# Products with B for two states at a time in an eight-core selective-scan layer

**Trace summary.** One profiled execution on the slowest core, in us unless ns is written; L12 is line 12 of the kernel. 1 busy time (PEld: TensorE's weight loads), 2 busy tenths in 40 slices (PEclk: granted clock), 3 DMA queues, 4 the chain that ended last, 5 costly groups with the idle time before them and its releaser, 6 DMA issues.

```text
span 4171.0 us, 55393 instructions; the slowest of 8 cores (4145.9 to 4171.0 us)
## 1 busy us (share of the span) xinstructions
PE 2831.5 (68%) x11792; PEld 1085.7 (26%) x11792; DVE 3623.2 (87%) x3739; ACT 2508.0 (60%) x3339; POOL 2656.9 (64%) x2383
## 2 busy tenths in 40 slices
PE   2556748367475357466678796866669777796969
PEld 1212213022021113022223242322224333342424
DVE  3259998799999899999999999999999999999931
ACT  2477876767868476857464555556755464655632
POOL 1047676566766676766778777776778787565610
PEclk7777869578587569587689897988779888897989
DMA  9543556644545735643635344633344536354545
GB/s 168 137 114 123 156 146 178 177 124 147 153 145 152 164 118 164 184 130 109 208 96 178 101 146 159 197 127 114 106 138 154 168 111 198 110 148 141 158 133 160
DMA packets 256615, 608.95 MB, mean 146 GB/s; under 512 B 25088, under 2 KB 128096, under 8 KB 248096
## 3 DMA queue, kind: packets, MB, share of 16 engines
q1 hardware_dynamic: 245584, 579.51, 45.1%
q0 software_dynamic: 10704, 25.90, 4.2%
HBM read 498.82 MB, written 140.77 MB: 153 GB/s over the span
## 4 chain that ended last, share of the span: by engine, by line
PE 30%; issue 24%; DVE 20%; ACT 13%; DMA 6%; POOL 2%; SPq 2%; DVEq 1%; ACTq 0%; POOLq 0%
DVE b_h L1305 11%; PE ps_w L1549 9%; ACT ps_dA L958 5%; DVE r_bt L1267 4%; PE ps_w L1563 4%; PE ps_w L1523 3%; PE ps_y L1594 3%; PE ps_w L1464 3%; PE ps_w L1458 3%; POOL r_tmp L1669 2%; DMA r_w<-wout_bf 2%; ACT b_u L859 1%; ACT b_s L863 1%; DMA r_w<-wmod 1%; ACT b_s L838 1%
## 5 line engine op out<-in xcount | busy, mean ns | idle before, releaser
L1669 POOL TENSOR_TENSOR r_tmp<-b_h,b_C 128x1024 bf16<-128x1024 f32 (+1 forms) x1280 | 2224.2, 1738 | 966.6 <-DVE r_bt L1267 896.1
L1305 DVE TENSOR_TENSOR_SCAN b_h<-ps_dA,st_h,r_bt 128x1024 f32<-128x1024 f32 (+1 forms) x1280 | 2450.3, 1914 | 85.8 <-ACT ps_dA L958 63.2
L958 ACT ACTIVATE ps_dA<-r_g,c_A 128x1024 f32<-128x1024 bf16 (+1 forms) x1280 | 1206.9, 944 | 755.0 <-DVE b_h L1305 747.2
L1594 PE MATMUL ps_y<-r_tmp,c_eye 128*128 128x512 bf16 x2048 | 795.1, 457 | 761.5 <-POOL r_tmp L1669 635.2
L1267 DVE TENSOR_TENSOR r_bt<-r_g,b_B 128x1024 bf16<-128x1024 bf16 (+1 forms) x1280 | 751.0, 587 | 5.6 <-DMA r_g<-g_hbm 5.1
L1665 POOL COPY st_h<-b_h 128x1 f32<-128x1 f32 x1024 | 392.8, 384 | 339.8 <-DVE b_h L1305 250.4
L1594 PEld LDWEIGHTS ps_y<-r_tmp,c_eye 128*128 128x128 bf16 x2048 | 182.0, 101 | 1215.6 <-issue 1111.0
L1549 PE MATMUL ps_w<-b_t,r_w 128*128 128x512 bf16 x2048 | 484.0, 387 | 18.1 <-ACT b_t L909 18.1
L1563 PE MATMUL ps_w<-b_u,r_w 128*128 128x512 bf16 x2048 | 476.3, 382 | 0.0
L1458 PE MATMUL ps_w<-b_u,r_w 128*128 128x512 bf16 x896 | 236.0, 411 | 78.6 <-DVE b_s L1146 74.5
L1549 PEld LDWEIGHTS ps_w<-b_t,r_w 128*128 128x128 bf16 x2048 | 202.9, 99 | 270.8 <-issue 40.4
(11 more groups left out here) (184 smaller groups left out, 2730.0 us busy)
## 6 DMA issues: line engine op xcount, KB each, us to landing
r_w<-w2q_bf SPq DMA_DIRECT2D x144, 512.0 KB, 4.4
r_w<-win_bf SPq DMA_DIRECT2D x112, 640.0 KB, 4.7
r_w<-w1q_bf SPq DMA_DIRECT2D x128, 512.0 KB, 4.0
r_g<-g_hbm SPq DMA_DIRECT2D x48, 1024.0 KB, 6.5
g_hbm<-b_u SPq DMA_DIRECT2D x128, 256.0 KB, 2.5
r_w<-wout_bf SPq DMA_DIRECT2D x64, 512.0 KB, 4.4
b_u<-xs SPq DMA_DIRECT2D x32, 512.0 KB, 7.1
g_hbm<-b_u SPq DMA_DIRECT2D x32, 512.0 KB, 4.1
```

The costliest lines, as they stand in the source:

```text
L958: act.activation(ps_dA[u % 2][:, 0:t], r_g[j % 2][:, 0:t], AF.Exp, scale=c_A[:, g * NS + n:g * NS + n + 1]).then_inc(s_dA, 1)
L1305: dve.tensor_tensor_scan(r_h[u % 3][:, 0:t], ps_dA[u % 2][:, 0:t], r_bt[u % 3][:, 0:t], st_h[:, col:col + 1], op0=OP.mult, op1=OP.add).the ...
L1594: mm = pe.matmul(ps_y[:, hh * 512:(hh + 1) * 512], c_eye[:], r_tmp[v % 4][:, hh * 512:(hh + 1) * 512], start=(n == 0), stop=False)
L1669: pool.tensor_tensor(r_tmp[v % 4][:, 0:t], r_h[v % 3][:, 0:t], b_C16[:, o:o + t], OP.mult).then_inc(s_tmp, 1)
```

**Starting point.**

| what | value |
|---|---|
| times of three runs | 4162.87, 4333.41, 4347.16 us |
| span of the profiled execution | 4171.0 us |
| cores in that execution | 4145.9 to 4171.0 us, granted clock 0.800 to 0.807 |
| VectorE busy | 3623.2 us (87%) |
| GpSimd busy | 2656.9 us (64%) |
| ScalarE busy | 2508.0 us (60%) |
| TensorE busy | 2831.5 us (68%) |

**Reference program.**

```python
def step(h, inp):
    u_t, dt_t, B_t, C_t = inp
    dA = jnp.exp(dt_t[:, :, None] * A)
    h = dA * h + (dt_t * u_t)[:, :, None] * B_t[:, None, :]
    y = jnp.einsum('bdn,bn->bd', h, C_t)
    return (h, y)
```

**Patch.** In the three chunks of 1024 tokens a unit is still one state, but `inject` runs for every second unit only and writes two neighbouring tiles of `b_bt` (now four) with one instruction over 128 x 2 x 1024, the factor from `r_g` broadcast over the two. In the two chunks of 512 a unit is now a pair of states: two exps into the halves of a `ps_dA` tile, one product with B over 2 x 512, two scans into the halves of `r_h`, one product with C over 2 x 512. There are 16 x 16 x 3 + 16 x 8 x 2 = 1024 units. GpSimd copies the last columns of two states with one instruction, ahead of each second product in the chunks of 1024. `r_tmp` has three tiles instead of four. The steps of the other phases are spread over the new units, so that a unit of a short chunk has two where it had one; the gate's product with `r_yg` on VectorE moves one unit earlier and stands ahead of the other phases' steps.

```diff
@@ -31,8 +31,48 @@
 HT = HID // 128
 EPS = 1e-5
 PAIR = 2 * FT * 128 + 4 * 128
-NU = NCH * G * NS
-GU = G * NS
+PER = [SS // _t for _t in LENGTH]
+UNITS = [(_c, _g, _m * PER[_c]) for _c in range(NCH) for _g in range(G) for _m in range(NS // PER[_c])]
+NU = len(UNITS)
+NG = NCH * G
+GROUP_AT = [UNITS.index((_j // G, _j % G, 0)) for _j in range(NG)] + [NU]
+CHUNK_AT = [GROUP_AT[_c * G] for _c in range(NCH)] + [NU]
+GROUP_OF = [_c * G + _g for _c, _g, _n in UNITS] + [NG] * 8
+
+
+def turn(u):
+
+    return GROUP_OF[u], u - GROUP_AT[GROUP_OF[u]]
+
+
+def unit_of(c, g, n):
+    return GROUP_AT[c * G + g] + n // PER[c]
+
+
+DECAYS = [0]
+for _c, _g, _n in UNITS:
+    DECAYS.append(DECAYS[-1] + PER[_c])
+
+
+INJECTS = []
+for _u, (_c, _g, _n) in enumerate(UNITS):
+    INJECTS.append((INJECTS[-1] if _u else 0) + (PER[_c] == 2 or _u % 2 == 0))
+
+
+COPY_BEHIND, COPIES = [], []
+_l = 0
+for _u, (_c, _g, _n) in enumerate(UNITS):
+    COPY_BEHIND.append(_c < NCH - 1 and (PER[_c] == 2 or _u % 2 == 1))
+    _l += COPY_BEHIND[-1]
+    COPIES.append(_l if COPY_BEHIND[-1] or _c == NCH - 1 else _l + 1)
+
+
+def state_column(c, g, n):
+
+    k = g * NS + n
+    if c >= 1 and PER[c - 1] == 1 and unit_of(c - 1, g, n - n % 2) % 3 == 2:
+        return k + 1 if k % 2 == 0 else k - 1
+    return k
 
 
 XD = 112
...
@@ -61,7 +101,7 @@
     [("in", 1), ("in", 2), ("in", 3), ("in", 4), ("mod", 1), ("in", 5), ("in", 6), ("rs", 0), ("out", 0),
      ("out", 1), ("out", 2), ("in", 7), ("out", 3), ("out", 4)])
 BACK = [("out", 5), ("out", 6)]
-BACK_FIRST = 4 * GU + 10
+BACK_FIRST = CHUNK_AT[NCH - 1] + 5
 EPILOGUE = [("out", 7)]
 ORDER = []
 for _p, _i in EARLY + FRONT + steps_of(BACK + EPILOGUE):
...
@@ -75,11 +115,12 @@
 
 
 BESIDE = []
-for _u in range(GU):
-    BESIDE.append(share(FRONT[:GU], GU, _u))
-for _u in range(3 * GU):
-    BESIDE.append(share(FRONT[GU:], 3 * GU, _u))
-for _u in range(BACK_FIRST - 4 * GU):
+FIRST_STEPS = 256
+for _u in range(CHUNK_AT[1]):
+    BESIDE.append(share(FRONT[:FIRST_STEPS], CHUNK_AT[1], _u))
+for _u in range(CHUNK_AT[NCH - 1] - CHUNK_AT[1]):
+    BESIDE.append(share(FRONT[FIRST_STEPS:], CHUNK_AT[NCH - 1] - CHUNK_AT[1], _u))
+for _u in range(BACK_FIRST - CHUNK_AT[NCH - 1]):
     BESIDE.append([])
 for _u in range(NU - BACK_FIRST):
     BESIDE.append(share(steps_of(BACK), NU - BACK_FIRST, _u))
...
@@ -251,10 +295,11 @@
     r_g = ring("r_g", 2, [128, 4 * SS], BF16)
     b_B16 = sb("b_B16", [128, NS * SS], BF16)
     b_C16 = sb("b_C16", [128, NS * SS], BF16)
-    r_bt = ring("r_bt", 3, [128, SS], BF16)
+    b_bt = sb("b_bt", [128, 4 * SS], BF16)
+    r_bt = [b_bt[:, i * SS:(i + 1) * SS] for i in range(4)]
     b_h = sb("b_h", [128, 3 * SS], F32)
     r_h = [b_h[:, i * SS:(i + 1) * SS] for i in range(3)]
-    r_tmp = ring("r_tmp", 4, [128, SS], BF16)
+    r_tmp = ring("r_tmp", 3, [128, SS], BF16)
     r_yg = ring("r_yg", 2, [128, SS], BF16)
 
     w_u0 = [b_B16[:, j * 1024:(j + 1) * 1024] for j in range(G)]
...
@@ -948,25 +994,26 @@
                 mod(i)
 
         def decay(u):
-            j, n = divmod(u, NS)
-            g = j % G
-            if n == 0:
+            c, g, n = UNITS[u]
+            j, m = turn(u)
+            if m == 0:
                 act.wait_ge(s_g[j % 2], 16 * (j // 2 + 1))
             if u >= 2:
                 act.wait_ge(s_scan, u - 1)
-            t = LENGTH[j // G]
-            act.activation(ps_dA[u % 2][:, 0:t], r_g[j % 2][:, 0:t], AF.Exp, scale=c_A[:, g * NS + n:g * NS + n + 1]
-                           ).then_inc(s_dA, 1)
+            t = LENGTH[c]
+            for k in range(PER[c]):
+                act.activation(ps_dA[u % 2][:, k * t:(k + 1) * t], r_g[j % 2][:, 0:t], AF.Exp,
+                               scale=c_A[:, g * NS + n + k:g * NS + n + k + 1]).then_inc(s_dA, 1)
 
         before_scan()
         for p, i in EARLY:
             bg(p, i)
         decay(0)
         for u in range(NU + 8):
-            j, n = divmod(u, NS)
+            j, m = turn(u)
             if u + 1 < NU:
                 decay(u + 1)
-            if n == 2 and j >= 1:
+            if m == 2 and j >= 1:
                 act.wait_ge(s_yD, j)
                 if j >= 3:
                     act.wait_ge(s_ygst[(j - 1) % 2], 16 * ((j - 1) // 2))
...
@@ -1254,26 +1301,57 @@
 
         def inject(u):
 
-            j, n = divmod(u, NS)
-            c, g = divmod(j, G)
-            if n == 0:
+            c, g, n = UNITS[u]
+            j, m = turn(u)
+            if m == 0:
                 dve.wait_ge(s_g[j % 2], 16 * (j // 2 + 1))
             if g == 0 and n % 2 == 0:
                 dve.wait_ge(s_B[n // 2], 16 * (c + 1 + (c >= 1)))
+            t, k = LENGTH[c], PER[c]
+            if u >= 4:
+                dve.wait_ge(s_scan, u - 3 if k == 2 else u - 2)
+            if k == 2:
+                dve.tensor_tensor(r_bt[u % 4].rearrange("p (n t) -> p n t", t=t),
+                                  r_g[j % 2][:, t:2 * t].unsqueeze(1).broadcast_to((128, 2, t)),
+                                  b_B16[:, n * SS:(n + 2) * SS].rearrange("p (n t) -> p n t", t=SS)
+                                  [:, :, BCOL[c]:BCOL[c] + t], OP.mult).then_inc(s_bt, 1)
+            else:
+                dve.tensor_tensor(b_bt[:, u % 4 * SS:(u % 4 + 2) * SS].rearrange("p (n t) -> p n t", t=t),
+                                  r_g[j % 2][:, t:2 * t].unsqueeze(1).broadcast_to((128, 2, t)),
+                                  b_B16[:, n * SS:(n + 2) * SS].rearrange("p (n t) -> p n t", t=SS),
+                                  OP.mult).then_inc(s_bt, 1)
+
+        def scan(u):
+
+            c, g, n = UNITS[u]
+            dve.wait_ge(s_bt, INJECTS[u])
             if u >= 3:
-                dve.wait_ge(s_scan, u - 2)
+                dve.wait_ge(s_tmp, u - 2)
+                dve.wait_ge(s_st, COPIES[u - 3])
+            if c >= 1:
+                dve.wait_ge(s_st, COPIES[unit_of(c - 1, g, n + PER[c] - 1)])
             t = LENGTH[c]
-            o = n * SS + BCOL[c]
-            dve.tensor_tensor(r_bt[u % 3][:, 0:t], r_g[j % 2][:, t:2 * t], b_B16[:, o:o + t], OP.mult
-                              ).then_inc(s_bt, 1)
+            for k in range(PER[c]):
+                dve.wait_ge(s_dA, DECAYS[u] + k + 1)
+                col = state_column(c, g, n + k)
+                d = dve.tensor_tensor_scan(r_h[u % 3][:, k * t:(k + 1) * t], ps_dA[u % 2][:, k * t:(k + 1) * t],
+                                           r_bt[u % 4][:, k * t:(k + 1) * t], st_h[:, col:col + 1],
+                                           op0=OP.mult, op1=OP.add)
+            d.then_inc(s_scan, 1)
 
         before_scan()
         for p, i in EARLY:
             bg(p, i)
         inject(0)
         for u in range(NU + 8):
-            j, n = divmod(u, NS)
-
+            j, m = turn(u)
+            if m == GATE_AT and j >= 1:
+                dve.wait_ge(s_yv, j)
+                if j <= G:
+                    dve.wait_ge(s_gr[(j - 1) % 2], 16 * ((j - 1) // 2 + 1))
+                t = LENGTH[(j - 1) // G]
+                dve.tensor_tensor(r_yg[(j - 1) % 2][:, 0:t], r_yg[(j - 1) % 2][:, 0:t],
+                                  r_g[(j - 1) % 2][:, 3 * t:4 * t], OP.mult).then_inc(s_yg, 1)
             if 1 <= u <= NU:
                 for p, i in BESIDE[u - 1]:
                     bg(p, i)
...
@@ -1282,28 +1360,10 @@
                     dve.wait_ge(s_pa, k + 1)
                     dve.tensor_scalar(pr_f, pr_f, MAGIC - 128.0, MAGIC + 127.0, op0=OP.max, op1=OP.min
                                       ).then_inc(s_pv, 1)
-            if n == 4 and j >= 1:
-                dve.wait_ge(s_yv, j)
-                if j <= G:
-                    dve.wait_ge(s_gr[(j - 1) % 2], 16 * ((j - 1) // 2 + 1))
-                t = LENGTH[(j - 1) // G]
-                dve.tensor_tensor(r_yg[(j - 1) % 2][:, 0:t], r_yg[(j - 1) % 2][:, 0:t],
-                                  r_g[(j - 1) % 2][:, 3 * t:4 * t], OP.mult).then_inc(s_yg, 1)
-            if u + 1 < NU:
+            if u + 1 < NU and (PER[UNITS[u + 1][0]] == 2 or u % 2 == 1):
                 inject(u + 1)
             if u < NU:
-                col = u % GU
-                dve.wait_ge(s_dA, u + 1)
-                dve.wait_ge(s_bt, u + 1)
-                if u >= 3:
-                    dve.wait_ge(s_tmp, u - 2)
-                if 3 <= u < NU - GU + 3:
-                    dve.wait_ge(s_st, u - 2)
-                elif u >= NU - GU:
-                    dve.wait_ge(s_st, u - GU + 1)
-                t = LENGTH[u // GU]
-                dve.tensor_tensor_scan(r_h[u % 3][:, 0:t], ps_dA[u % 2][:, 0:t], r_bt[u % 3][:, 0:t], st_h[:, col:col + 1],
-                                       op0=OP.mult, op1=OP.add).then_inc(s_scan, 1)
+                scan(u)
         for p in EPILOGUE:
             for i in range(phase_steps(p)):
                 bg(p, i)
...
@@ -1585,17 +1645,18 @@
         for u in range(NU + 8):
             if 2 <= u < NU + 2:
                 v = u - 2
-                j, n = divmod(v, NS)
```

(92 more changed lines are left out.)

**Estimate beforehand.** VectorE's issue of scan and product with B was taken to bound the scans' stretch. From 4163 us, 75 us for fewer products and 10 us for less waiting came off, giving 4078 us, range 4020 to 4145.

**After the run.** The kernel now needs 2.1% more time.

The changed kernel is slower: 1.021 times the kernel before, 95% interval 1.015 to 1.027. Its runs took 4249.51 to 4281.95 us where those of before took 4158.43 to 4171.24 us. That is 88 us lost where 85 were forecast as gained. (Runs in which the cores of one die show a clearly lower clock are left out on both sides, in the experiments too.)

A forecast was written before the change was run, and what follows sets the result against it.

The forecast's parts named there:

- What comes off that pair of instructions comes off the end: Scans' stretch, 760 to 3500 us: VectorE's issue of scan and product with B sets the pace, so time saved there shortens the kernel.
- Less waiting, "perhaps 10 us": Between scans u-1 and u+1: a whole pair product gives ScalarE's exponential 3.6 us instead of 3.0, easing waits by perhaps 10 us.
- The saving by durations: Products with B, half as many: 60 us plus 49 us, together 109; at least 51 after overlap; 75 taken.
- The way to no gain that was named: State copy before each second GpSimd product delays the next product with B by 0.2 us; 77 us return, giving 4155 us.
- Merging two states: Products with B: two over 512 columns become one over 1024, saving 190 ns each, times 256, 49 us.

**Why the prediction was wrong.**

**The cause.** In the long chunks (768 of the 1024 units, each one state over 1024 columns) one product with B stood ahead of each scan before. It did two things besides its arithmetic. It spaced the steps of the layer's other phases evenly: without other steps, scans followed each other every 2.84 us. And it held back GpSimd's product, which waits for it, until VectorE's steps were over. With one wide product (over 2 x 1024 columns) for two scans the scans follow each other after 2.26 and 3.38 us in turn (medians), and in every second slot nothing holds GpSimd. The placement alone costs 66 us: with two narrow products in the place of the wide one the long chunks took 2775 us, with the same 768 narrow products one in each unit 2709 us (mean of four cores). The wide instruction wins 25 us of that. So the place is what made the long chunks slower; net they lose 41 us to it, about half of the 88 us that the kernel lost.

**"What comes off that pair of instructions comes off the end": this step failed.** VectorE was busy for 95% of the long stretch, and that was read as: its own issue is the only limit. But some steps on it are links of a round over TensorE and ScalarE: one step's result goes through matmuls and a ScalarE instruction before the next step can start. That round takes 3.2 us in the timeline. When only a scan stands in it, VectorE waits for the rest; in the longer slot that follows nothing is given back, as the step there was ready anyway, and VectorE takes its instructions in the order of the program in every timeline here. The wait of the step that closes the round was 19 us before and 20 with a narrow product in each unit, 43 us with the wide product and 44 with two narrow ones in its place, on the same core and with nearly the same count of waits (41 to 44). Always the same one of the two steps fell into the short slot. Whether shifting the steps by one unit would hide the round behind the long slot, no run shows.

**Less waiting, "perhaps 10 us": this step failed too.** It looked at one wait only, that of the scan for the exp, and in the long chunks, of which it spoke, even that one did not ease: 29 us before, 31 after on core 5. What fell was the scans' wait for exps in the short chunks, from 35 to 6 us, where a tile now holds the exps of two states. The waits of all the other steps on VectorE were not looked at. VectorE's idle time rose by 108 us on core 5, 41 of them in the long chunks.

**The saving by durations: about right where it was taken low.** It was put at 109 us by durations and at least 51 once the overlap of neighbouring instructions is taken off. The wide product took 1254 ns on average, against the 1217 that were read from a row of the same form. With its place held fixed it won 25 us in the long chunks, as much as the lower bound gave for them, 384 x (155 - 90 ns) = 25. So the overlap between instructions has to come off in full; the middle that was taken, 75 us, was too high even without the rest.

**The way to no gain that was named: a collision with GpSimd, but mostly in another place.** It was that GpSimd's second product, late by the copy of states, would hold up the next product with B, for up to 77 us. That one ran at a median of 1219 ns and a mean of 1254, so this cost at most some 35 ns a time, 13 us. The larger collision came one slot earlier, where GpSimd is free to start beside VectorE's steps: an operation of 0.69 us took 2.45. By the means of four groups of instructions this costs some 25 us, part of the 66 for the placement, and it vanished when each unit had its product again (683 ns instead of 835, 680 instead of 818).

**The short chunks.** Merging two states was put at 49 us by durations, 24 for each chunk. The last chunk got 6 us shorter, the first stretch 38 us longer. With single states in the short chunks again the kernel took 4225 us, 30 less, of which the first stretch has 22. In that stretch, on core 5, the steps of the `in` phase waited 1 us before, 72 with pairs and 6 with single states again, while the scans' wait for exps went from 33 to 6 and back to 33. That this comes from two dependent steps standing in one unit is argued and not shown: bunching two steps beside single states cost 111 us, but through the exps, which pairs hardly wait for.

**What stays open.** With three tiles for GpSimd's products instead of four the kernel before took 0.998 of its time; in the changed kernel this was not tried. Moving the gate's product back behind the other steps gave no gain, 4256 to 4266 us, but it says little: its wait went away, and in its new place it took 1205 ns instead of 680, 48 times, beside GpSimd's product. Of the 88 us some 13 in the long chunks and 17 before them have no experiment of their own. With a product in each unit again the gate's product still waited 12 us in the long chunks of core 5, where it had not waited before the change, so its early place is the likely source of the 13; that is not shown.

**What to carry to other kernels.**

An instruction on the busiest engine can also be a spacer. Before merging two of them into one, look at what runs between: which chain over other engines has to come round in the gap that gets shorter, and which engine starts by that instruction's semaphore. Judge the waits of every kind of step on that engine, not only those of the pair that is changed, and take from the sum the overlap that each removed instruction already had. To tell the price of an instruction from the price of its place, put two narrow ones where the wide one stands, then spread them.

**What the runs showed of the hardware.**

- A VectorE operation over 128x1024 in float32 from SBUF to SBUF, begun 0.23 us after a GpSimd product of two SBUF operands, ended 0.56 us after it: 2.45 us instead of 0.69. The one over 128x1024 in bf16 (`b_u` from two parts of `b_u`), begun 0.93 us after such a product, took 1.74 us instead of 0.68. A scan that takes one input from PSUM, begun 0.22 us after such a product, kept its 2.35.
- GpSimd's product kept 2.12 to 2.13 us in these cases; it was VectorE that waited.
- The copy of two columns of states took 0.18 us beside a scan and 0.50 when it began 0.22 us after a product with B, which kept its 0.67, so there GpSimd was the one held.
